# A four-layer graph network on one core: edges counted in 50 target ranges instead of 10 tiles, first attention's value products in groups of tiles

## The chip, the core and the metric

One Trainium2 chip, one core. The metric is the device time of one execution in microseconds (us). Engines: PE (TensorE) multiplies matrices, PEld is its weight load, DVE (VectorE) and ACT (ScalarE) work elementwise, POOL (GpSimd) does little here, SP (SyncE) issues most of the DMAs. Engines run their own instruction streams and meet at semaphores.

## The reference, cut to what matters

1250 nodes with 512 features and 20000 edges (`src`, `dst`, sorted by `dst`) pass through four graph layers. The change touches the edge counts, which every layer uses, and the attention of layer 0.

```
def _L0_gnn_ref(h, W, a, base_w, spline_w, edge_index):
    HW = h @ W
    row, col = (edge_index[0], edge_index[1])
    s = HW @ a[:OUT_F, 0]
    t = HW @ a[OUT_F:, 0]
    e = jax.nn.leaky_relu(s[row] + t[col], negative_slope=ALPHA)
    m = jax.ops.segment_max(e, row, num_segments=N_NODES)
    ex = jnp.exp(e - m[row])
    den = jax.ops.segment_sum(ex, row, num_segments=N_NODES)
    att = ex / den[row]
    agg = jax.ops.segment_sum(att[:, None] * h[col], row, num_segments=N_NODES)
    grid = _grid()
    basis = _b_splines(agg, grid)
    out = jax.nn.silu(agg) @ base_w.T + jnp.einsum('nip,oip->no', basis, spline_w)
    return out
```

## The kernel before, in words

**Dense counts.** The kernel turns the edge list into a dense 1250x1250 matrix of counts and works with dense attention after that. The 20000 edges lie as 160 chunks of 125 edges. For each of ten tiles of 125 targets (`d`) DVE makes, for each chunk that may hold edges of the tile, two one-hot matrices (`one_hot`, L954 and L955): 125 edges x 1250 sources, and 125 edges x 125 targets. PE multiplies them into three PSUM banks (`count`, L1391, three matmuls of 512, 512 and 226 columns). One such chunk for one tile is called a **visit** here. Chunks are taken in batches of four (`U = 4`); which batches a tile needs stands in a small table that DVE computes from the edges (L919 to L949), so the loop over batches (`Fori`, L966 on DVE, L1431 on PE) has a trip count read from it (L960, L961, L1425).

**Around the counting.** ACT copies a counted tile to SBUF (`copy_counts`, L607) into one of three buffers `ct`; SP writes it to `count_t_dram` (L407, L408, in parts of 112 and 13 rows). PE transposes the tile (L1419), and ACT takes the result twice (L628 as counts, L629 as logarithm). Between the visits PE also computes the row of target scores `t_row` (item "t", three pieces, L1410) and the column of source scores `s08` (item "s", L1414, 80 instructions). PE works through one list of items in order; ACT through the matching list.

**First attention.** When all items are taken, DVE prepares each tile `t` of ten (`prepare`: L992, L993, L997), ACT exponentiates (L649), DVE divides (`divide`: L982, L984, L986), PE transposes the probabilities (`turn_p`, L1448, ten transposes into psB), ACT places them (`place0`, L655), PE multiplies them with X (`multiply0`, L1467, 40 matmuls of 125 columns, 80 instructions since f32 takes two), ACT takes the result to OT (`take0`, L659).

**Spline stage and the rest.** From OT the spline layer is built: ACT and DVE make `basis` n, PE multiplies it with spline weights n (L1545, 17 us of PE for each n), which SP loads into three slots `pslot`. The first three weights are loaded as soon as the counts are written. Then SP writes the masks, waits for them, and reads the transposed counts back (L431, L432: 20 DMAs). The later stages (second attention, graph convolution, four transformer blocks with dense masked attention) are the same before and after.

## Time and profile before

| | |
|---|---|
| median of 3 runs | 2749.73 us (2749.22 to 2753.62) |
| the profiled execution | 2754.73 us, span 2752.4 us, mean granted TensorE clock 0.98 |
| busy share of the span | PE 97%, PEld 61%, DVE 58%, ACT 40%, POOL 4% |
| chain that ended last | PE 89%, DVE 4%, ACT 3%, issue 3%, DMA 1% |
| DMA | 262.41 MB, mean 95 GB/s |

The profile comes from one execution. A share of busy time is an average over stages: whether PE, DVE or a queue ends a stage last is read stage by stage.

### The profile page before, as it was taken

To read this page: it belongs to the slowest core of one execution; us is meant where nothing else is said; L and a number is where in the kernel's file an instruction comes from. 1 tells how busy PE (TensorE), PEld (TensorE's weight loads), DVE (VectorE), ACT (ScalarE), POOL (GpSimd) and SP (SyncE) were. 2 spreads that over 40 slices of the span, in tenths; PEclk is the share of its full clock that TensorE was granted. 3 is DMA by queue.
4 is the path that set the end of the run, shared out by engine and by line. 5 is a ranking of instruction groups with operands and counts; after the bars stand their busy time and mean duration, and the time that the engine had idled before them with its cause. 6 is when DMAs were issued, how large, how long until landed. Compare 5 with 4: busy or idle time off the path is not lost.

```text
span 2752.4 us, 39645 instructions
## 1 busy us (share of the span) xinstructions
PE 2658.4 (97%) x15785; PEld 1670.7 (61%) x15785; DVE 1594.6 (58%) x2637; ACT 1109.1 (40%) x1482; POOL 115.0 (4%) x95
## 2 busy tenths in 40 slices
PE   8989999998999799999999999999999999999998
PEld 5769544458977544666644666644566644566654
DVE  8674686637999544645445544454544554454553
ACT  2233454426988622544311544311534411444411
POOL 0000000001000001000010100010100010100010
PEclk9989999998999899999999999999999999999999
DMA  5243211101122302656502655602656601665702
GB/s 167 73 156 108 60 61 61 61 33 39 32 59 63 94 31 59 168 139 153 121 18 67 164 134 135 149 18 57 147 139 139 166 18 31 153 142 136 185 1 75
DMA packets 181131, 262.41 MB, mean 95 GB/s; under 512 B 27627, under 2 KB 130282, under 8 KB 178528
## 3 DMA queue, kind: packets, MB, share of 16 engines
q1 hardware_dynamic: 180141, 258.87, 36.4%
q8 instruction: 122, 2.00, 0.3%
q10 hardware_dynamic: 816, 1.12, 0.1%
q14 instruction: 52, 0.43, 0.1%
HBM read 225.49 MB, written 34.44 MB: 94 GB/s over the span
## 4 chain that ended last, share of the span: by engine, by line
PE 89%; DVE 4%; ACT 3%; issue 3%; DMA 1%; DVEq 0%; SPq 0%; ACTq 0%
PE psA L1761 12%; PE psC L1778 7%; PE psB L1805 7%; PE psB L1798 5%; PE psB L1778 5%; PE psD L1734 5%; PE psC L1734 5%; PE psB L1545 3%; PE psA L1545 3%; PE psC L1872 2%; PE psB L1593 2%; PE psD L1872 2%; PE psC L1545 2%; PE psD L1545 2%; PE psB L1391 2%
## 5 line engine op out<-in xcount | busy, mean ns | idle before, releaser
L855 ACT ACTIVATE MP<-MP,cols 125x1250 f32<-125x1250 f32 x160 | 214.1, 1338 | 426.3 <-DVE cols L1277 426.3
L1778 PE MATMUL psC<-MP 32*128 32x320 f32 (+1 forms) x1280 | 371.7, 439 | 6.6 <-DVE MP L1289 6.6
L1778 PE MATMUL psD<-MP 32*128 32x320 f32 (+1 forms) x1280 | 371.7, 439 | 0.0
L1778 PE MATMUL psB<-MP 32*128 32x290 f32 (+3 forms) x2560 | 371.7, 429 | 0.0
L1778 PEld LDWEIGHTS psB<-MP 32*128 32x128 f32 (+1 forms) x2560 | 293.3, 187 | 12.0 <-issue 0.3
L1289 DVE STREAM_TRANSPOSE MP<-MP 128x1280 f32<-128x1280 f32 x160 | 241.4, 1509 | 60.6 <-PE psB L1778 60.6
L1778 PEld LDWEIGHTS psC<-MP 32*128 32x128 f32 (+1 forms) x1280 | 234.2, 188 | 53.5 <-issue 19.6
L1277 DVE CUSTOM_DVE_ANT_0 MP<-psA,OT 125x1250 f32<-125x1250 f32 x107 | 156.2, 1460 | 182.6 <-PE psA L1761 177.5
L860 ACT ACTIVATE MP<-MP,cols 125x1250 f32<-125x1250 f32 x160 | 214.0, 1338 | 89.7 <-DVE cols L1282 89.7
L1778 PEld LDWEIGHTS psD<-MP 32*128 32x128 f32 (+1 forms) x1280 | 234.2, 188 | 0.0
L1805 PE MATMUL psB<-XT,WS 128*128 128x512 f32 (+1 forms) x576 | 216.3, 518 | 4.0 <-ACT MP L850 4.0
L1761 PE MATMUL psA<-QK 128*125 128x512 f32 (+1 forms) x480 | 184.0, 518 | 4.9 <-DVE cols L1277 2.6
L1761 PE MATMUL psA<-MP 128*125 128x512 f32 (+1 forms) x480 | 184.4, 519 | 3.3 <-DVE cols L1277 3.0
L595 POOL TENSOR_TENSOR X<-X,bias 125x512 f32<-125x512 f32 x80 | 100.1, 1271 | 1942.1 <-DVE MP L1241 1219.5
L1805 PEld LDWEIGHTS psB<-XT,WS 128*128 128x128 f32 x576 | 105.9, 189 | 86.7 <-issue 79.7
L1798 PEld LDWEIGHTS psB<-WS,XT 128*128 128x128 f32 (+1 forms) x1280 | 149.7, 189 | 12.8 <-issue 12.3
L1798 PE MATMUL psB<-WS,XT 128*128 128x128 f32 (+1 forms) x1280 | 155.9, 277 | 0.0
L834 ACT ACTIVATE cols<-moments,eps 125x1 f32<-125x1 f32 x90 | 26.5, 295 | 309.1 <-DVE moments L1224 309.1
L1761 PEld LDWEIGHTS psA<-QK 128*125 128x125 f32 x480 | 86.2, 187 | 105.5 <-issue 96.9
L1734 PE MATMUL psC<-WS,OT 128*125 128x512 f32 x320 | 144.6, 594 | 4.1 <-DVE OT L1310 4.1
L1761 PEld LDWEIGHTS psA<-MP 128*125 128x125 f32 x480 | 85.1, 187 | 100.5 <-issue 94.4
L1734 PE MATMUL psD<-WS,OT 128*125 128x512 f32 x320 | 143.9, 592 | 0.0
(310 smaller groups left out, 4463.3 us busy)
## 6 DMA issues: line engine op xcount, KB each, us to landing
OT<-mask_dram SPq DMA_DIRECT2D x107, 546.9 KB
MP<-mask_dram SPq DMA_DIRECT2D x53, 546.9 KB
MP<-value_dram SPq DMA_DIRECT2D x192, 128.0 KB, 4.5
MP<-in_spline_w SPq DMA_DIRECT2D x18, 1024.0 KB, 5.0
MP<-value_dram SPq DMA_DIRECT2D x64, 256.0 KB, 7.4
WS<-in_m_w SPq DMA_DIRECT2D x8, 1024.0 KB, 9.6
OT<-mask_dram SPq DMA_DIRECT2D x107, 63.5 KB
value_dram<-VH SPq DMA_DIRECT2D x48, 128.0 KB, 2.9
```

The lines of the kernel that those rows point to most:

```text
L595: pool.tensor_tensor(X[0:TP, t, :], X[0:TP, t, :], bias3[0:TP, :], ALU.add).then_inc(bias3_added, 1)
L855: act.activation(p, p, ACT.Exp, bias=own(shift2, i), scale=-1.0, accum_out=own(den2, i)).then_inc(exped, 1)
L860: act.activation(p, p, ACT.Copy, scale=own(inv2, i)).then_inc(prob_ready, 1)
L1277: dve.tensor_tensor_reduce(strip_p[i % 2][0:TP, 0:N], psA[0:TP, 0:N], mask_slot[i % 3][0:TP, :], -1.0, NO_ROW, ALU.add, ALU.min, own(shift ...
L1289: dve.transpose(turned_at(n, t), strip_p[i % 2].rearrange("p (c x) -> p c x", x=128)).then_inc(turned, 1)
L1545: mm = pe.matmul(bank, basis[n % 3][:, c, TP * i:TP * (i + 1)], pslot[n % 3][:, c, :], start=(k == 0 and c == 0), stop=(k == NB - 1 and c ...
L1734: mm = pe.matmul(acc[t % 2][0:TP, :], tile_of(OT, f, t), w[:, f, :], start=(f == 0), stop=(f == FC - 1))
L1761: mm = pe.matmul(psA[0:TP, c0:c0 + w0], q[:, TP * t:TP * (t + 1)], k[:, c0:c0 + w0], start=True, stop=True)
L1778: mm = pe.matmul(strip_ps[a_][:, 0:T * w], values4[32 * a_:32 * a_ + rows, block, :], p_t[32 * a_:32 * a_ + rows, :, c, 32 * k:32 * k + w] ...
L1798: mm = pe.matmul(piece_ps[0:nodes.stop - nodes.start, DH * k:DH * (k + 1)], XT[:, f, nodes], wslot[2][:, f, DH * h:DH * (h + 1)], start=(f ...
L1805: mm = pe.matmul(piece_ps[:, 0:w0], wslot[s][:, f, DH * (h + 1):DH * (h + 2)], XT[:, f, c0:c0 + w0], start=(f == 0), stop=(f == FC - 1))
L1872: mm = pe.matmul(acc[k % 2][:, 0:w0], wslot[1][:, f, 128 * o:128 * (o + 1)], XT[:, f, c0:c0 + w0], start=(f == 0), stop=(f == FC - 1))
```

## The change

**Counting.** The targets are cut into 50 windows of 25, handled in 25 pairs, and the sources into five parts of 250. A target one-hot now has 125 columns that mean (part of the source, target within the window), by a key `2048*part + dst`; the source one-hot has 250 columns (source within its part). One matmul of 250 columns makes the visit. Each window has three visits written out ("heads", in two sets of slots by `w % 2`) and a loop of at least one more visit, which uses a single slot (`loop_src`, `loop_key`; `loop_used` lets DVE write it again). The table holds first chunk, trip count and a running sum for each window; its 30 numbers for ten windows are read at once (`LOADED = 10`). It is computed from extra inputs (`edge_rows`, `window`) in another way, with PE transposes.

**Around it.** ACT copies a pair of windows (500 columns), item "b" transposes it in four matmuls; `s08` is no longer computed by PE item "s" but comes as row 127 of `t_row`, by a store and a load of 1250 single numbers. The counts are written for each pair; the counts for reading by source five times in all. Reading back the transposed counts takes 50 DMAs of 25 partitions.

**First attention.** The value products are made in groups of 1, 2, 4 and 3 tiles, so that the matmuls have 125, 250, 500 and 375 columns; the transposes of later tiles stand between them, the last four results are taken by ACT within the spline stage, and DVE divides tile 0 before it finishes tile 1. Spline weights 1 and 2 now wait for the last product (`acc_ready`), since group 3's operand lies in their slots.

```diff
-U = 4
-EB = EC // U
+PARTS, QW = 5, N // 5
+DW = TP // PARTS
+WINDOWS = N // DW
+PAIRS = WINDOWS // 2
+HEADS_W = 3
+PAD = 4
+LOADED = 10
+ER = EC // 2
+KEY = 2048
...
+GROUPS0 = ((0, 1), (1, 3), (3, 7), (7, T))
+TURNS0 = {1: (1,), 2: (2,), 4: (3,), 5: (4,), 6: (5,), 7: (6,), 8: (7,), 9: (8,), 10: (9,)}
...
+        pt0 = [v.rearrange("p (j c) -> p j c", j=T) for v in
+               (VH[:, 0:N], WS[:, 0:2 * N], XT[:, :, :].rearrange("p c n -> p (c n)"), PT[:, 2048:2048 + 3 * N])]
...
+        ROW_AT = {3: 0, 6: 1, 9: 2}
+
+        def items_after(p):
+
+            return ([("t", ROW_AT[p])] if p in ROW_AT else []) + ([("b", p - 1)] if p else [])
...
+                if p == max(ROW_AT) + 1:
+                    sp.wait_ge(item_taken, p + 2)
+                    sp.dma_start(rows_dram[0:1, :], t_row[127:128, :]).then_inc(s_in, 16)
+                if p == max(ROW_AT) + 2:
+                    sp.wait_ge(s_in, 16)
+                    sp.dma_start(s08[0:TP, :], rows_dram[0].rearrange("(t p) -> p t", p=TP), allow_slow_non_contiguous=True).then_inc(s_in, 16)
+                if p >= 6 and p % 5 == 1:
+                    g = p // 5 - 1
+                    sp.wait_ge(cb_copied, 5 * (g + 1))
+                    rows_out(count_dram[:, :, 2 * TP * g:2 * TP * (g + 1)].rearrange("j p c -> p j c"),
+                             PT[:, 1500 + 2500 * (g % 2):4000 + 2500 * (g % 2)].rearrange("p (j c) -> p j c", j=T), cb_out[g % 2])
...
+            sp.dma_start(pslot[0], a["spline_w"][0]).then_inc(w_in[0], 16)
...
-                sp.dma_start(M[0:112, t, :], count_t_dram[t][0:112]).then_inc(ct_in, 16)
-                sp.dma_start(M[112:TP, t, :], count_t_dram[t][112:TP]).then_inc(ct_in, 16)
-            for n in range(3, 2 * NB):
-                sp.wait_ge(basis_used, n - 2)
+                for k in range(TP // DW):
+                    p, half = divmod(t * (TP // DW) + k, 2)
+                    sp.dma_start(M[DW * k:DW * (k + 1), t, :].rearrange("d (r q) -> d r q", r=PARTS),
+                                 count_t_dram[p][:, QW * half:QW * (half + 1)].rearrange("(r d) q -> d r q", r=PARTS)).then_inc(ct_in, 16)
+            for n in range(1, 2 * NB):
+                if n == 1:
+                    sp.wait_ge(acc_ready, A1)
+                if n >= 3:
+                    sp.wait_ge(basis_used, n - 2)
                 sp.dma_start(pslot[n % 3], a["spline_w"][n % NB]).then_inc(w_in[n % 3], 16)
...
+            def copy_counts(p):
+                act.wait_ge(head_used, 2 * HEADS_W * (p + 1))
+                if p >= R:
+                    act.wait_ge(ct_out[p % R], 32 * (p // R))
+                act.activation(ct[p % R][0:TP, :], bank_A[p % 3][0:TP, 0:2 * QW], ACT.Copy).then_inc(ct_copied, 1)
...
-                if t >= 2:
-                    act.wait_ge(acc_ready, t - 1)
-                act.activation(pt0[t % 2][0:TP, :, :], blocks_B[0:TP, :, 0:TP], ACT.Copy).then_inc(placed, 1)
-
-            def take0(t):
...
+            for k in range(FC * 3):
+                take0(k)
+                for t in TURNS0.get(k, ()):
+                    place0(t)
+                    if t + 2 < T:
+                        exponent0(t + 2)
...
+                if n == 2:
+                    take0(A1 - 2)
...
-            for d in range(T):
-                first_b = dve.value_load(table[0:1, d:d + 1], min_val=0, max_val=EB - 2)
-                batches = dve.value_load(table[0:1, T + d:T + d + 1], min_val=2, max_val=EB)
-                for u in range(U):
-                    if d:
-                        dve.wait_ge(hot_used[d - 1], before * U + (u + 1))
-                    one_hot(d, first_b * U + u, u)
-                with dve.Fori(1, batches) as r:
-                    b = nc.s_assert_within(first_b + r, 0, EB - 1, skip_runtime_bounds_check_because="first + batches is at most EB by construction")
-                    for u in range(U):
-                        dve.wait_ge(hot_used[d], r * U + (u + 1))
-                        one_hot(d, b * U + u, u)
-                before = batches
...
+            def one_hot(w, chunk, src_slot, key_slot):
+                dve.tensor_scalar(src_slot, iota16[0:TP, :], src_q[0:TP, bass.ds(chunk, 1)], None, ALU.is_equal)
+                return dve.tensor_scalar(key_slot, key16[0:TP, :], float(DW * w), edge_key[0:TP, bass.ds(chunk, 1)], ALU.add, ALU.is_equal)
+
+            def head(w, k, chunk):
+                if w >= 2:
+                    dve.wait_ge(head_used, HEADS_W * (w - 2) + k + 1)
+                one_hot(w, chunk, head_src[0:TP, w % 2, k, :], head_key[0:TP, w % 2, k, 0:TP]).then_inc(head_ready, 1)
+
+            for w in range(WINDOWS):
+                if w % LOADED == 0:
+                    _, loaded = nc.values_load_multi_w_load_instructions(table[0:1, 3 * w:3 * (w + LOADED)], engines=[mybir.EngineType.DVE])
+                chunk, extras, before = loaded[3 * (w % LOADED):3 * (w % LOADED) + 3]
+                chunk = nc.s_assert_within(chunk, 0, EC - 1, skip_runtime_bounds_check_because="the table holds at most EC - 1 as first")
+                before = nc.s_assert_within(before, 0, EC * WINDOWS)
+                extras = nc.s_assert_within(extras, 1, EC, skip_runtime_bounds_check_because="the table holds 1 to EC as extra")
+                head(w, 0, chunk)
+                with dve.Fori(0, extras) as r:
+                    dve.wait_ge(loop_used, before + r + 1)
+                    b = nc.s_assert_within(chunk + r + 1, 0, EC + PAD - 1, skip_runtime_bounds_check_because="first + extra + 2 is below 164 by construction")
+                    one_hot(w, b, loop_src[0:TP, :], loop_key[0:TP, 0:TP]).then_inc(loop_ready, 1)
+                for k in range(1, HEADS_W):
+                    b = nc.s_assert_within(chunk + extras + k, 0, EC + PAD - 1, skip_runtime_bounds_check_because="first + extra + 2 is below 164 by construction")
+                    head(w, k, b)
 
...
+            raw(0)
+            masked(0)
+            raw(1)
+            divide(0)
+            masked(1)
+            raw(2)
+            masked(2)
+            for t in range(1, T):
                 divide(t)
                 if t + 2 < T:
-                    prepare(t + 2)
+                    raw(t + 2)
...
-            for d in range(T):
-                if d >= 2:
-                    pe.wait_ge(ct_copied, d - 1)
-                batches = pe.value_load(table[0:1, T + d:T + d + 1], min_val=2, max_val=EB)
-                for u in range(U):
-                    pe.wait_ge(hot_ready[d], u + 1)
-                    count(d, u, u == 0).then_inc(hot_used[d], 1)
-                for what in items_after_first_batch(d):
...
+            def count_head(w, k):
+                pe.wait_ge(head_ready, HEADS_W * w + k + 1)
+                bank = bank_A[w // 2 % 3][0:TP, QW * (w % 2):QW * (w % 2 + 1)]
+                pe.matmul(bank, head_key[0:TP, w % 2, k, 0:TP], head_src[0:TP, w % 2, k, :],
+                          start=(k == 0), stop=(k == HEADS_W - 1)).then_inc(head_used, 1)
+
+            for w in range(WINDOWS):
+                if w % 2 == 0 and w >= 6:
+                    pe.wait_ge(ct_copied, w // 2 - 2)
+                if w % LOADED == 0:
+                    _, loaded = nc.values_load_multi_w_load_instructions(table[0:1, 3 * w:3 * (w + LOADED)], engines=[mybir.EngineType.PE])
+                _, extras, before = loaded[3 * (w % LOADED):3 * (w % LOADED) + 3]
+                before = nc.s_assert_within(before, 0, EC * WINDOWS)
+                extras = nc.s_assert_within(extras, 1, EC, skip_runtime_bounds_check_because="the table holds 1 to EC as extra")
+                count_head(w, 0)
+                with pe.Fori(0, extras) as r:
+                    pe.wait_ge(loop_ready, before + r + 1)
+                    bank = bank_A[w // 2 % 3][0:TP, QW * (w % 2):QW * (w % 2 + 1)]
+                    pe.matmul(bank, loop_key[0:TP, 0:TP], loop_src[0:TP, :], start=False, stop=False).then_inc(loop_used, 1)
+                for k in range(1, HEADS_W):
+                    count_head(w, k)
+                if w % 2:
+                    for what in items_after(w // 2):
+                        do_item(what)
+            do_item(("b", PAIRS - 1))
 
             def turn_p(i):
 
...
-            def multiply0(t):
-                pe.wait_ge(placed, t + 1)
-                if t >= 2:
-                    pe.wait_ge(acc_taken, t - 1)
-                for c in range(FC):
-                    for j in range(T):
-                        mm = pe.matmul(acc[t % 2][:, TP * c:TP * (c + 1)], X[0:TP, j, 128 * c:128 * (c + 1)], pt0[t % 2][0:TP, j, :], start=(j == 0), stop=(j == T - 1))
...
+                g, c = divmod(k, FC)
+                t0, t1 = GROUPS0[g]
+                if c == 0:
+                    pe.wait_ge(placed, t1)
+                if k >= 2:
+                    pe.wait_ge(acc_taken, k - 1)
+                for j in range(T):
+                    mm = pe.matmul(acc[k % 2][:, 0:TP * (t1 - t0)], X[0:TP, j, 128 * c:128 * (c + 1)], pt0[g][0:TP, j, :], start=(j == 0), stop=(j == T - 1))
                 mm.then_inc(acc_ready, 1)
...
+            turn_p(0)
+            for k in range(A1):
+                multiply0(k)
+                for t in TURNS0.get(k, ()):
                     turn_p(t)
...
```

DVE in the counting: the first two of four visits in a loop turn before (`ISA` rows are register operations, OT holds the one-hots), and now a window down to the end of its loop; two more visits follow.

```order
L966 UNCONDITIONAL_BRANCH
L966 ISA
L954 ISA [waits hot_used1]
L954 TENSOR_SCALAR OT<-VH,WS 125x1250
L955 ISA
L955 TENSOR_SCALAR OT<-VH,WS 125x125
L969 REGISTER_ALU
L954 ISA [waits hot_used1]
L954 TENSOR_SCALAR OT<-VH,WS 125x1250
L955 ISA
L955 TENSOR_SCALAR OT<-VH,WS 125x125
```

```order
L1003 ISA x2
L990 ISA [waits head_used]
L990 TENSOR_SCALAR OT<-VH,WS 125x250
L991 ISA
L991 TENSOR_SCALAR OT<-VH,WS 125x125
L1006 UNCONDITIONAL_BRANCH
L1006 ISA
L990 ISA [waits loop_used]
L990 TENSOR_SCALAR OT<-VH,WS 125x250
L991 ISA
L991 TENSOR_SCALAR OT<-VH,WS 125x125
L1006 REGISTER_ALU
L1006 COMPARE_AND_BRANCH
```

Every window now passes one loop (entry, one or more turns, exit) and two register rows of its own; the wide one-hot has 250 columns instead of 1250, the narrow one keeps 125.

PE at the start of the first attention, before and now (psB takes the transposes, psC and psD the products).

```order
L1448 MATMUL psB<-ident_sb,MP 125x125 [waits prob_ready,x_in]
L1448 MATMUL psB<-ident_sb,MP 125x125 x9
L1448 MATMUL psB<-ident_sb,MP 125x125 [waits placed,prob_ready]
L1448 MATMUL psB<-ident_sb,MP 125x125 x9
L1467 MATMUL psC<-WS,X 128x125 [waits placed]
L1467 MATMUL psC<-WS,X 128x125 x39
```

```order
L1500 MATMUL psB<-ident_sb,MP 125x125 [waits prob_ready,x_in]
L1500 MATMUL psB<-ident_sb,MP 125x125 x9
L1521 MATMUL psC<-VH,X 128x125 [waits placed]
L1521 MATMUL psC<-VH,X 128x125 x9
L1521 MATMUL psD<-VH,X 128x125 x10
L1500 MATMUL psB<-ident_sb,MP 125x125 [waits placed,prob_ready]
L1500 MATMUL psB<-ident_sb,MP 125x125 x9
L1521 MATMUL psC<-VH,X 128x125 [waits acc_taken]
```

The first product no longer stands behind the transposes of tile 1; these stand between its second and third quarter.

## Rows read from the trace of the kernel before

**Rows 1.** Page, part 1: busy time, share, instructions.
```profile
PE 2658.4 (97%) x15785; PEld 1670.7 (61%) x15785; DVE 1594.6 (58%) x2637; ACT 1109.1 (40%) x1482; POOL 115.0 (4%) x95
```

**Rows 2.** Chain of waits, 0 to 320 us: start, us, engine, what.
```profile
16.83 8.41 PE psA L1391 x33
...
70.69 3.70 PE psD L1410 x8
...
119.93 13.08 PE psD L1414 x80
...
174.43 1.52 DVE MP L992
...
184.59 1.43 DVE MP L992
...
190.26 2.46 PE psB L1448 x10
...
203.20 1.09 PE psB L1448 x10
...
283.40 8.93 PE psD L1467 x80
292.33 10.30 PE psA L1545 x24
```

**Rows 3.** Groups by line, 0 to 190 us: busy us, mean ns, idle before, releasers.
```profile
L954 DVE TENSOR_SCALAR OT<-VH,WS 125x1250 bf16<-125x1250 int16 x196 | 106.4, 543 | 29.6 <-PE psB L1391 19.3 <-PE psA L1391 8.5 <-issue 1.8
...
L629 ACT ACTIVATE MP<-psC,tiny 125x500 f32<-125x500 f32 (+1 forms) x17 | 10.2, 601 | 0.0
```

**Rows 4.** Timeline of DVE in the counting: start, us, instruction.
```profile
29.58 0.54 DVE L954 TENSOR_SCALAR OT<-VH,WS 125x1250 bf16<-125x1250 int16 x1
30.04 0.25 DVE L955 TENSOR_SCALAR OT<-VH,WS 125x125 bf16<-125x125 int16 x1
30.20 0.54 DVE L954 TENSOR_SCALAR OT<-VH,WS 125x1250 bf16<-125x1250 int16 x1
```

**Rows 5.** Chain of waits, 24 to 31 us, pieces on DVE's sequencer.
```profile
27.96 0.06 DVEq L954
...
28.09 0.06 DVEq L955
```

**Rows 6.** L966 and L960 on DVE's sequencer: count, duration ns min/median/max.
```profile
L966 DVEq FUSED_REGOPS  x39: 70/70/70, 16.3 to 163.2; - x39
L966 DVEq ALU_OP  x39: 40/40/40, 21.4 to 165.1; - x39
L966 DVEq COMPARE_BRANCH  x39: 50/56/67, 21.5 to 165.2; - x39
...
L960 DVEq TENSOR_LOAD <-table x10: 300/304/549, 13.6 to 155.1; - x10
L960 DVEq FUSED_REGOPS  x10: 190/190/206, 14.1 to 155.4; - x10
```

**Rows 7.** Windows: busy us of engines, granted clock, DMA share, GB/s.
```profile
125.00:130.00 5.00, 5.00 (x26) 5.00 (x25) 0.00 (x0) 0.00 (x0) 0.00 (x0) 0.50 0.00 0
...
150.00:155.00 5.00, 5.00 (x26) 2.62 (x24) 5.00 (x18) 0.00 (x0) 0.00 (x0) 1.00 0.30 74
```

**Rows 8.** Timeline of SP's DMA issues, 0 to 35 us.
```profile
14.30 14.23 SPq L400 DMA_DIRECT2D bv_all<-in_b_skip  x1
...
33.08 1.79 SPq L404 DMA_DIRECT2D WS<-in_W_gatT  x1
34.91 0.50 SPq L407 DMA_DIRECT2D count_t_dram<-MP  x1
```

**Rows 9.** DMA view, 0 to 300 us: issues, KB, us to landing.
```profile
WS<-in_W_gatT SPq DMA_DIRECT2D x1, 1024.0 KB, 14.9
```

**Rows 10.** Windows, DMA share and GB/s at the end of the line.
```profile
18.00:22.00 4.00, 4.00 (x13) 2.41 (x12) 2.85 (x8) 0.34 (x2) 0.00 (x0) 1.00 0.33 130
...
265.00:270.00 5.00, 5.00 (x48) 5.00 (x47) 1.19 (x3) 1.40 (x3) 0.00 (x0) 1.00 1.02 263
```

More of the change, by code:

```diff
@@ L149, in program @@
         a_dst = sb("a_dst", [128, T, H1])
-        table = sb("table", [1, 2 * T], I32)
         a16 = VH[:, 1024:1024 + T * 2 * H1].rearrange("p (t k) -> p t k", t=T)
@@ new lines, in program @@
+        edge_i = WS[:, 0:2 * EC].bitcast(I32)
+        rows_i = WS[0:ER, 400:400 + 2 * TP].bitcast(I32).rearrange("p (g k) -> p g k", g=2)
+        src_f = WS[:, 800:800 + EC]
+        dst_f = WS[:, 1000:1000 + EC]
+        part_f = WS[:, 1200:1200 + EC]
+        src_q = WS[:, 1400:1400 + EC + PAD]
+        edge_key = WS[:, 1600:1600 + EC + PAD]
+        window = WS[:, 1800:1800 + 2 * WINDOWS + 4]
+        row_max, row_min, row_low = (WS[0:ER, 1920 + 2 * i:1922 + 2 * i] for i in range(3))
+        reaches = WS[0:ER, 1940:1940 + 4 * WINDOWS].rearrange("p (k w) -> p k w", k=4)
@@ L1377, in _ @@
         def _(pe):
-            for d in range(T):
-                pe.sem_inc(hot_used[d], U)
-            pe.wait_ge(graph_dve, 7 + T)
-            pe.matmul(psC[0:1, 0:T * EB], ones_bf[0:TP, 0:1], in_batch[0:TP, :], start=True, stop=True).then_inc(memb_sum, 1)
+            pe.sem_inc(loop_used, 1)
+            pe.wait_ge(ident_in, 16)
+            pe.wait_ge(graph_dve, 15)
+            for k in range(4):
+                mm = pe.transpose(psC[0:WINDOWS, ER * k:ER * (k + 1)], holds[:, k, :], ident[0:ER, 0:ER])
+            mm.then_inc(table_turned, 1)
+            pe.wait_ge(graph_dve, 25)
+            each = psC[0:1, 2 * EC:2 * EC + 3 * WINDOWS].rearrange("p (w k) -> p k w", k=3)
+            pe.matmul(each[:, 0, :], first, ident[0:WINDOWS, 0:WINDOWS], start=True, stop=True)
+            pe.matmul(each[:, 1, :], extra, ident[0:WINDOWS, 0:WINDOWS], start=True, stop=True)
+            pe.matmul(each[:, 2, :], extra, window[0:WINDOWS, WINDOWS + 4:], start=True, stop=True).then_inc(table_turned, 1)
             pe.wait_ge(w0_in, 32)
@@ L1386, in _ @@
             mm.then_inc(u_ready, 1)
-            pe.wait_ge(table_ready, 2)
-            def count(d, u, first):
-                for c, w in COLS:
-                    mm = pe.matmul(count_ps[d % 2][0:TP, c:c + w], one_dst[0:TP, u, :], one_src[0:TP, u, c:c + w], start=first, stop=False)
-                return mm
+            pe.wait_ge(table_ready, 1)
             item = [0]
@@ L1407, in do_item @@
                 if what[0] == "t":
+                    pe.wait_ge(xt_in, 16)
                     c0, w0 = COLS[what[1]]
                     for f in range(FC):
[L1410 to L1419 removed]
@@ L1440, in _ @@
-            for what in LAST_ITEMS:
-                do_item(what)
+                        mm = pe.matmul(bank[:, 0:w0], u_wide[:, f, :], XT[:, f, c0:c0 + w0], start=(f == 0), stop=(f == FC - 1))
+                else:
+                    p = what[1]
+                    blocks = bank[0:TP, 0:2 * QW].rearrange("p (h r w c) -> p h w r c", h=2, r=PARTS, w=2)
+                    pe.wait_ge(ct_copied, p + 1)
+                    for w in range(2):
+                        for h in range(2):
+                            mm = pe.transpose(blocks[:, h, w, :, :], ct[p % R][0:TP, QW * w + TP * h:QW * w + TP * (h + 1)], ident[0:TP, 0:TP])
```

305 lines of the change are left out of this document (135 added, 170 removed).

## The prediction, made before the change ran

> **What bounds the kernel now.** The page gives PE 97% of the span [rows 1], but that is a mean over stages; everything that changes lies before 292.3 us, where the spline stage begins [rows 2]. So I read the chain of waits there first. It shows the first visit on PE at 16.8, the end of the counting at 174.4 (DVE's L992, its first work on the attention), the first product at 192.7 (190.26 + 2.46) and the spline stage at 292.3. After that PE is busy without a gap and nothing is changed, so the gain is what 292.3 becomes earlier, unless spline weights come late.
>
> In the counting the chain names PE, yet the groups by line show both sides: 196 visits, DVE idle 27.8 us before them for PE and busy the rest [rows 3]. The timeline shows why DVE paces it where it is not stopped: the wide one-hot starts 0.46 us before the narrow one, the narrow one 0.16 before the next, 0.62 us a visit [rows 4]. Three PE items stop it: the score pieces (3.70 each for the wide two) and item "s" (13.08) [rows 2]. In the attention PE paces from 192.7: 8.93 of products and 1.09 of transposes a tile [rows 2].
>
> **Visits.** Counted over the reference's own edges, the old batches make 196 visits, as in the trace, and the new windows 208: 42 windows of four and 8 of five (one more loop turn). There are not fewer visits; each must be cheaper.
>
> **One window on DVE.** The step of 0.46 for 1250 columns and 0.16 for 125 make 0.264 ns a column and 0.127 fixed, so a 250-column one-hot takes 0.19, a visit 0.35, four 1.41 us. The sequencer may be slower. The chain shows it issuing one register operation with its instruction in 0.13 (27.96 to 28.09) [rows 5], so a visit 0.26 and four 1.05. The window's own pair of register rows is a bounds check like L960's, 0.19 + 0.02 and pauses: 0.28. The loop's pieces last 0.07, 0.04 and 0.06 [rows 6] plus a move; with the jumps' pauses, which no row isolates, I take 0.5 (at least 0.2, the pieces alone; at most 0.9, if each jump waits like a table read). Sum 1.83; reading the table once in ten windows adds 0.3 to 0.55 [rows 6], so 1.9 a window. Bounds: 1.5, if the sequencer hides behind the engine, and 3.2, if the two never overlap.
>
> **The counting step by step.**
> - Start. PE's 32 small matmuls end at 16.8 and the first visit follows [rows 2]. They now stand behind four transposes and three small matmuls of the new table, which I put 1.3 us later: 18.1. Bounds 0 to +4: the chain of small DVE steps is about as long as the old one. DVE is then 1.5 windows ahead, where the single loop slot stops it.
> - 48.5 windows x 1.9 = 92.2. Eight further loop turns x 0.95 (two one-hots 0.35, PE's matmul and the two crossings 0.6, since the slot is single) = 7.6.
> - Score pieces. PE is blocked 3.7 at full clock, 7.4 at half. DVE can run on 2.5 us. PE now streams 250 columns about every 0.45 us, a quarter of the time. The trace has a stretch with PE always "busy" on one-column matmuls whose granted clock was 0.50 (1.2 GHz), and one of wide matmuls at 1.00 (2.4 GHz) [rows 7]. I take half clock for a piece's first part, 5.6 us plus 1.0 of transposes, so 4 lost twice and 2 for the narrow piece: 10. Bounds 4 (full clock throughout) and 15 (half throughout). The Trainium skill ("TensorE: Matmul & The Clock Gate", Part 1: The HAM clock gate) says that the share of pulses the array gets follows how busy it has been lately; that speaks for the half clock here and against the change, and by it the sum keeps the 10, not the 4.
> - Write-out. ACT may copy pair 3 only when pair 0 is written. SP first issues a write at 34.9, behind a 14.2 us stand at bv_all and behind W_gatT [rows 8], and W_gatT needs 14.9 us to land [rows 9], 48.0. I put pair 0's landing at 46. ACT then copies pair 3 and takes the score piece by 47.7; PE meanwhile stands before pair 3's transposes, which it would reach at 42.6 at most with DVE ahead: 6 us lost (0 if the queue is empty at 37, 9 if it lands at 50). Before, three buffers of a whole tile each lasted past it.
> - Item "s", 13.08 of PE, goes; its replacement by two DMAs has some 50 us until it is needed. Without that cover it would cost the landing time of two transfers, a few us.
> - ACT's three passes of 500 columns a pair, 0.6 each [rows 3], make 1.8 against DVE's 3.8, so they hide.
> - End: copy, transposes, two takes of the last pair, 3.1 instead of 8 for a tile.
>
> 18.1 + 92.2 + 7.6 + 10 + 6 + 3.1 = 137.0, against 174.4: 37.4 us earlier.
>
> **First attention.** DVE needs 5.67 a tile (184.59 to 190.26, next tile's L992 to this one's probabilities) [rows 2]. Before, tile 0's division ended when tile 2's L992 began, 10.2 after the counting; now it moves ahead of tile 1's last pass (about 1.6): first transposes at +8.6, 2.46 long as in the row, placed in 1.2 (1250 columns, two of L629's passes), first product at +12.4 instead of +18.3. Then PE: 2.2 a quarter (first one 4.2, half clock), the transposes of tiles 1 and 2 ready at +15.9 and +21.6, group 1 from +25.5. Products: 80 instructions in 8.93 are 112 ns each for 125 columns; the 512-column ones of the spline take 10.30/24 = 429, 0.838 ns a column [rows 2]. So groups of 250, 500, 375 columns need 16.8, 33.5, 25.1 = 75.4 instead of 9 x 8.93 = 80.4. Loads hide, as they do in the spline row. With seven transposes of 1.09 (tiles 3 to 9) and 1.4 for placing tile 6 before group 2, the last product ends at about +110; before, 292.3 - 174.4 = 117.9. Gain 7.9. Bounds 3 (waits for placement at each group) and 11 (clock up at once). The four late results wait in ACT's spline order; the first (piece 12) is taken at +92, the third at +104, all before PE needs the bank, so nothing.
>
> **Reading back the counts.** 50 DMAs of 25 partitions, 6.25 MB, are issued once the masks are out, about +57 (194 us). How fast such a DMA runs no row shows. X, whose 125 partitions go in one DMA, moved at a third of the engines' share and 130 GB/s; the same counts in parts of 112 and 13 rows at 1.02 and 263 [rows 10]. At 130: 48 us, until 242. Spline weights 1 are issued at 247, land by 255, and are needed at 264: 9 us of cover, cost 0. The nearest row is X, and I take it. The Trainium skill ("DMA: Bandwidth & Descriptors", Why a DMA increments its semaphore by 16 and not by 1) has the number of engines as the largest up to 16 that divides both sides' slowest dimension: 5 for 125 and for 25, 16 for 112. The trace agrees for X and for 112; the rule speaks against the change, and by it 130 GB/s is the most.
>
> **Sum.** 37.4 + 7.9 = 45.3 us off the profiled execution's 2754.7: 2709.4. It stands 5.0 above the median, so I forecast a median of 2704.4, say 2705.
>
> **Rivals.**
> - A, faster: DVE's sequencer runs far enough ahead that the engine sets the pace, 1.5 a window. 48.5 x 0.4 = 19 more: 2685. For it: jumps cost nothing visible in the old loop. Against: there one jump stood against 2.5 us of engine work, here against 1.4.
> - B, handshakes: the single loop slot or PE's jumps add 0.4 to each window, 19 us: 2724. For it: one slot and a stop for each window. Against: the slot is free again some 1.8 us later.
> - C, weights late: the read-back's 1000-byte pieces run slower than X's 2048-byte ones. At 80 GB/s it ends at 272 and weights 1, landing at 279, come 15 us late: 2719. If a piece costs the same at half the size, 65 GB/s, the loss is 33: 2737. It costs from about 100 GB/s down. Against it: the cover of 9 us.
> - D, slower than before: DVE's sequencer does not run ahead across a loop's jump and its checks, so issue and work add up in each window: 1.83 + 1.41 = 3.24, 48.5 x 1.34 = 65 more: 2770. It decides from 2.83 us a window. Against it: the old sequencer stood a visit ahead of the engine [rows 4, 5].
> - E: the counting gains as said, but loads bound the wider products or group waits eat the 7.9: 2712.
>
> **How the numbers follow.** Forecast 0.58, A 0.12, B 0.10, C 0.10, D 0.04, E 0.06. The range 2687 to 2726 takes the forecast with its bounds (start, clock, write-out), E, most of B and C and part of A. A measurement of this kernel tells 0.2%, 5.5 us, from no change. Only D gives a longer time; the same time would need D about halfway. Faster 0.95, same 0.01, slower 0.04.
>
> **What would show it.** Right: DVE's window period 1.8 to 2.0 us with pauses that end in "issue"; the last take of ACT at about 137; one stop of PE near 40 to 48 behind ACT's copy of pair 3; granted clock 0.5 in much of the counting; products of 209, 419 and 314 ns an instruction; spline stage from about 247 with no wait for weights 1. Wrong: a window over 2.3 us, a PE wait on spline weights, or a wait of ACT on write-outs later in the counting, which I have put at nothing.

## The result, and the profile after

The changed kernel takes 2740.14 us (median of 20 runs, 2732.56 to 2752.52), the kernel before in the same comparison 2754.24. The ratio is 0.9952 with a 95% interval of 0.9939 to 0.9964: faster, by 13 us (the medians lie 14 apart). The prediction had the direction, and its time, 2705, and its range, 2687 to 2726, were too low.

The profiled execution spans 2737.9 us. Page of the changed kernel, the part to set beside [rows 1]:

```profile
span 2737.9 us, 37866 instructions
## 1 busy us (share of the span) xinstructions
PE 2609.4 (95%) x14824; PEld 1597.3 (58%) x14824; DVE 1556.7 (57%) x2662; ACT 1111.0 (41%) x1492; POOL 113.2 (4%) x96
```

PE has 49 us less to do than before, and the span is 14.5 us shorter: PE now waits more. Where it does, the chain of waits of the changed kernel tells (start, us, what), beside [rows 2]:

```profile
39.38 12.64 DMA count_t_dram<-MP
...
52.10 0.59 ACT MP L627
...
53.72 1.20 PE psC L1466 x4
54.92 6.89 issue
61.81 0.47 PE psA L1472
...
100.20 0.27 DVE OT L990
...
102.01 0.27 DVE OT L990
...
103.82 0.27 DVE OT L990
...
109.25 0.27 DVE OT L990
...
109.69 7.20 issue
...
166.20 1.52 DVE MP L1033
...
178.72 4.63 PE psC L1521 x20
183.35 2.62 PE psD L1521 x20
...
187.06 2.23 PE psC L1521 x20
...
215.20 8.65 PE psC L1521 x20
...
243.90 8.39 PE psD L1521 x20
252.28 6.32 PE psC L1521 x20
...
277.54 10.30 PE psA L1599 x24
```

Three things are to be seen. The windows follow each other on DVE every 1.81 us (100.20, 102.01, 103.82), as forecast. The counting ends at 166.2, not at 137.0, which is 8.2 us before the old 174.4; and the first attention takes 111.3 us from there (forecast 110, before 117.9). The spline stage begins at 277.5, 14.8 us earlier, and the span is 14.5 us shorter, so the gain is made before that point. And the counting has two stretches of 7 us for which the chain names neither an engine's work nor a transfer: "issue" at 54.92 and at 109.69.

What lies in those stretches is not in the groups of busy work, since register instructions don't count as busy. Asked by source line, the trace shows it (count, duration ns min/median/max, first and last start us): L1000 is the read of 30 table values into VectorE's registers, once in ten windows, L1479 the same on TensorE.

```profile
L1000 DVEq TENSOR_LOAD <-WS x5: 2315/2572/7672, 11.5 to 139.5; - x5
L1479 PEldq TENSOR_LOAD <-WS x5: 2628/2821/7743, 15.0 to 140.0; - x5
```

The same question for short stretches gives VectorE's reads of windows 10, 20, 30 and 40 one by one:

```profile
L1000 DVEq TENSOR_LOAD <-WS x1: 7672/7672/7672, 40.9 to 40.9; - x1
L1000 DVEq TENSOR_LOAD <-WS x1: 2318/2318/2318, 86.4 to 86.4; - x1
L1000 DVEq TENSOR_LOAD <-WS x1: 7516/7516/7516, 109.3 to 109.3; - x1
L1000 DVEq TENSOR_LOAD <-WS x1: 2315/2315/2315, 139.5 to 139.5; - x1
```

The prediction put such a read at 0.3 to 0.55 us, the price of the old single values [rows 6]. It costs 2.3 us in two of the places and 7.5 to 7.7 in the two others. The whole table starts at byte 10000 of its row; the groups of windows 10 and 30 start at bytes 10120 and 10360, 8 past a multiple of 16, the groups of 0, 20 and 40 on one. That is the first suspicion to test.

The second stop is the write-out. The table of waits from 15 to 180 us (engine, line, waited for: us in total, times, longest):

```profile
ACT MP L627 <- DMA count_t_dram<-MP: 21.4, 1, 21.4
...
PE psC L1466 <- ACT QK L640: 12.1, 1, 12.1
```

and SyncE's issues (start, us), beside [rows 8]:

```profile
15.41 14.21 SPq L409 DMA_DIRECT2D bv_all<-in_b_skip  x1
...
34.49 0.60 SPq L413 DMA_DIRECT2D WS<-in_W_gatT  x1
35.13 4.20 SPq L416 DMA_DIRECT2D count_t_dram<-MP  x1
```

Pair 0 lands at 52.0, where 46 was forecast. ACT's copy of pair 3 waits for it, PE waits 12.1 us behind ACT's score copy (forecast 6), and then PE begins its own slow read of the table, so it multiplies again only at 61.8.

### The profile page after: what moved, and what is told of

The parts are those of the page before. It is cut to its first block, busy times and chain, and to the rows that moved or that the text cites. A ratio compares the mean times of both kernels' runs of the same rounds, so it can differ in the third digit from the quotient of the medians.

```text
span 2737.9 us, 37866 instructions
## 1 busy us (share of the span) xinstructions
PE 2609.4 (95%) x14824; PEld 1597.3 (58%) x14824; DVE 1556.7 (57%) x2662; ACT 1111.0 (41%) x1492; POOL 113.2 (4%) x96
## 3 DMA queue, kind: packets, MB, share of 16 engines
q10 hardware_dynamic: 816, 1.12, 0.1%
## 4 chain that ended last, share of the span: by engine, by line
PE 86%; DVE 4%; issue 4%; ACT 3%; SPq 1%; DMA 1%; DVEq 0%; ACTq 0%
PE psA L1815 12%; PE psC L1832 7%; PE psB L1859 7%; PE psB L1852 5%; PE psB L1832 5%; PE psD L1788 5%; PE psC L1788 5%; PE psB L1599 3%; PE psA L1599 3%; PE psC L1926 2%; PE psB L1647 2%; PE psD L1926 2%; PE psC L1599 2%; PE psD L1599 2%; PE psC L1521 2%
## 5 line engine op out<-in xcount | busy, mean ns | idle before, releaser
L1832 PEld LDWEIGHTS psB<-MP 32*128 32x128 f32 (+1 forms) x2560 | 292.2, 186 | 11.7
L1852 PEld LDWEIGHTS psB<-WS,XT 128*128 128x128 f32 (+1 forms) x1280 | 149.8, 189 | 12.6 <-issue 12.3
L1788 PE MATMUL psD<-WS,OT 128*125 128x512 f32 x320 | 143.9, 592 | 0.0
```

The source lines that it names most:

```text
L1788: mm = pe.matmul(acc[t % 2][0:TP, :], tile_of(OT, f, t), w[:, f, :], start=(f == 0), stop=(f == FC - 1))
L1832: mm = pe.matmul(strip_ps[a_][:, 0:T * w], values4[32 * a_:32 * a_ + rows, block, :], p_t[32 * a_:32 * a_ + rows, :, c, 32 * k:32 * k + w] ...
L1852: mm = pe.matmul(piece_ps[0:nodes.stop - nodes.start, DH * k:DH * (k + 1)], XT[:, f, nodes], wslot[2][:, f, DH * h:DH * (h + 1)], start=(f ...
```

## The experiments

Times are ratios of each kernel to the kernel before in the same comparison. For the stages I read two marks of the chain: the first instruction of the attention on DVE (end of the counting; before 174.4, changed kernel 166.2) and the first 24 spline products (before 292.3, changed 277.5). They are sharper than the span, because what follows them moves by itself: the profiled `e3_split` below begins its spline stage 28.4 us earlier than before and spans 18.2 less, `e4_attention_alone` begins it 7.0 earlier and spans 18.5 less. In the later chain of an execution stand waits for loads of masks, in different places and numbers; the kernel before has two,

```profile
1749.52 9.05 DMA OT<-mask_dram
...
2169.97 8.65 DMA OT<-mask_dram
```

and its runs in this comparison spread over 15 us. No experiment here looked into these waits. The marks come from one execution of each kernel; the two kernels that are the same below differ in them by 1.4 and 1.7 us.

**The start address of the table groups.** `e1_aligned` gives each group of ten windows 32 columns instead of 30, so that all five start on a multiple of 16 bytes:

```diff
-        table = WS[0:1, 2500:2500 + 3 * WINDOWS].bitcast(I32)
+        table = WS[0:1, 2500:2500 + 32 * (WINDOWS // LOADED)].bitcast(I32)
...
-  table[0:1, 3 * w:3 * (w + LOADED)]
+  table[0:1, 32 * (w // LOADED):32 * (w // LOADED) + 3 * LOADED]
```

> The changed kernel, with each group of 30 table values moved to start at a multiple of 32 values (128 bytes) in SBUF; before, the groups of windows 10 and 30 started 8 bytes past a multiple of 16 and those of windows 0, 20 and 40 on one. Theory (the start address sets what a read of 30 values costs): all five reads take 2.3 to 2.6 us on VectorE and 2.6 to 2.9 us on TensorE, the two of 7.5 to 7.7 us are gone, and the time falls by about 10 us (5 at window 10, 5 at window 30) against the changed kernel, to a ratio of about 0.9915 against the kernel before. Rival (the reads of windows 10 and 30 are slow for what else runs then, such as transfers or the fetching of instructions): the slow reads stay at windows 10 and 30 and the time stays where the change has it, ratio 0.995.

(The groups lie 128 bytes apart, but the first starts at byte 10000, so what they share is a start on a multiple of 16, not of 128.)

Measured: ratio 0.9895 (0.9865 to 0.9925), the counting ends at 155.1, 11.1 us earlier, the spline stage begins 11.0 earlier. The two reads of over 7 us are gone (VectorE's line; the longest, 3.2 us, is window 30's):

```profile
L1000 DVEq TENSOR_LOAD <-WS x5: 2312/2328/3217, 11.0 to 128.4; - x5
```

`e2_shifted` moves the whole table by 8 bytes instead:

```diff
-        table = WS[0:1, 2500:2500 + 3 * WINDOWS].bitcast(I32)
+        table = WS[0:1, 2502:2502 + 3 * WINDOWS].bitcast(I32)
```

> The changed kernel with the whole table moved by 8 bytes. Theory (start address): the slow reads (7.5 to 7.7 us) are now those of windows 0, 20 and 40, and windows 10 and 30 take 2.3 to 2.8 us; the time against the changed kernel is about 5 us more at windows 20 and 40 each and 5 us less at 10 and 30 each, so about as long, up to 5 us longer through window 0, ratio 0.995 to 0.998 against the kernel before. Rival (another cause at these moments): the slow reads stay at windows 10 and 30, ratio 0.995.

Measured: 0.9941 (0.9922 to 0.9961), the counting ends at 164.9. Window 10's read and window 20's, in this order:

```profile
L1000 DVEq TENSOR_LOAD <-WS x1: 2991/2991/2991, 45.0 to 45.0; - x1
L1000 DVEq TENSOR_LOAD <-WS x1: 7199/7199/7199, 80.3 to 80.3; - x1
```

The pattern has turned over: windows 0, 20 and 40 take 7.1 to 7.3, windows 10 and 30 take 3.0 and 3.4. The code and the values are the same and the moments nearly so, while slow and fast have changed places; so the start address is the cause. The third kernel of this kind, `e10_four_bytes`, moves the spaced groups by one column of 4 bytes; it also holds the split loads of a later part, so it is read against the kernel with both edits (`e5_both`), and it ran once:

```diff
-        table = WS[0:1, 2500:2500 + 32 * (WINDOWS // LOADED)].bitcast(I32)
+        table = WS[0:1, 2501:2501 + 32 * (WINDOWS // LOADED)].bitcast(I32)
```

> The kernel with both edits (table groups at a multiple of 128 bytes apart, starting loads in two parts), with every group moved by 4 bytes. The groups seen so far started either on a multiple of 16 bytes (a read of 30 values 2.3 to 2.6 us where little is transferred) or 8 bytes past one (7.1 to 7.7). Theory (only a start on a multiple of 16 is read fast): all five reads take 7 to 8 us and the counting ends some 25 us later than the 143.9 of the kernel with both edits. Rival (it is 8 bytes past that is slow, for example because a boundary falls in the middle of the group): reads of 2.3 to 3.6 us and no change.

```profile
L1002 DVEq TENSOR_LOAD <-WS x5: 6982/7224/7710, 10.8 to 135.2; - x5
```

All five are slow, and the counting ends at 166.9, 22.9 us later than the same kernel with its groups on multiples of 16. An offset of 4 bytes costs the same as one of 8: 30 values take on average 0.24 us each there, and 0.077 each from a multiple of 16 at the best. Offsets of 12 bytes weren't tried.

**What the length of a read costs.** Both kernels below also hold the split loads, and are read against the kernel with both edits (`e5_both`), whose counting ends at 143.9. `e6_fifteen`:

```diff
-LOADED = 10
+LOADED = 5
...
-  table[0:1, 32 * (w // LOADED):32 * (w // LOADED) + 3 * LOADED]
+  table[0:1, 16 * (w // LOADED):16 * (w // LOADED) + 3 * LOADED]
```

> As the run with both edits, but the table is read five windows at a time (15 values, each group at a multiple of 64 bytes), so ten reads instead of five. Theory P (an aligned read fetches 16 bytes in 0.29 us: 2.32 us is 8 fetches for 30 values): 15 values take 4 fetches, 1.16 us, and the sum of all reads and the time stay as with 30. Rival Q (a fixed cost of about 2 us for a read of many values, little for each value): 15 values take 2.1 us or more, and the counting ends 5 x 2 = 10 us later, ratio higher by 0.003 to 0.004.

`e7_three`:

```diff
-LOADED = 10
+LOADED = 1
...
-  table[0:1, 32 * (w // LOADED):32 * (w // LOADED) + 3 * LOADED]
+  table[0:1, 4 * (w // LOADED):4 * (w // LOADED) + 3 * LOADED]
```

> As the run with both edits, but each window reads its own three values, at a multiple of 16 bytes: fifty reads. Theory P (16 bytes for each fetch): a read takes 0.3 us (0.25 to 0.45), fifty make 15 us against 11.6 for five of 30, so the counting ends 3 to 4 us later, or less if the short reads hide behind what VectorE has queued. Theory R (0.077 us for each value, no matter how they lie in 16 bytes): 0.23 us each, 11.5 us in sum, no difference. Rival Q (fixed cost of 2 us for each read): fifty reads make 100 us and the counting ends 90 us later, ratio 1.02.

VectorE's lines of the two, fifteen values ten times, then three values fifty times:

```profile
L1002 DVEq TENSOR_LOAD <-WS x10: 1537/1672/4805, 10.8 to 134.1; - x10
```

```profile
L1002 DVEq TENSOR_LOAD <-WS x50: 743/748/3090, 10.1 to 171.9; - x50
```

Undisturbed, 3 values take 0.75 us, 15 take 1.54, 30 take 2.31. All three models put ahead miss: by P fifteen values would take 1.16 and three 0.3, by R three would take 0.23, by Q 2 us. What fits the three is a fixed part of about 0.6 us and 0.05 to 0.07 for each value; the single values of [rows 6], at 0.30, lie under that line. In sum VectorE spends 13.2 us on five reads, 24.9 on ten and 47.3 on fifty. The counting ends at 143.9, 152.5 and 178.7: 8.5 us later with ten reads that take 11.7 more, 34.7 later with fifty that take 34.1 more. So little of a read hides, and reading per window, with ratio 0.9996 (0.9981 to 1.0011), gives away the gain of the change and of both edits with it. The run of ten stands at 0.9908 (0.9878 to 0.9938).

Some reads of the fifteens took 4.0 to 4.8 us though all groups lay on a multiple of 16. `e11_writes_later` asks whether the transfers of the moment do that:

```diff
-                if p >= 6 and p % 5 == 1:
+                if p >= 7 and (p % 5 == 2 or p == PAIRS + 1):
```

> The kernel that reads 15 values at a time, with the large write-outs of the counts (1.1 MB from SBUF, every fifth pair of windows) issued one pair later. In that kernel the reads at windows 15, 35 and 45 took 4.0, 4.5 and 4.8 us on VectorE with the DMA engines 0.8 to 0.93 busy, window 25's 2.1 at 0.46, and the six others 1.54 at 0.08 or less. Theory (a read of registers from SBUF is slowed by the transfers at that moment): the reads at windows 15, 35 and 45 fall to 1.5 to 2, and whichever read now lies in a write-out is slow instead; every read over 2 us stands in a stretch with a DMA share over 0.4. Rival (it is the place in the table or in the code): windows 15, 35 and 45 stay at 4.0 to 4.8 whatever is transferred.

Windows of the trace around the reads at windows 15, 35 and 45 with the write-outs as they were (stretch, busy times, granted clock, DMA share, GB/s):

```profile
54.20:58.20 4.00, 4.00 (x14) 2.04 (x14) 0.31 (x2) 0.55 (x2) 0.00 (x0) 0.90 0.82 248
...
106.60:111.00 4.40, 0.85 (x3) 0.36 (x2) 0.33 (x2) 0.00 (x0) 0.00 (x0) 0.50 0.94 277
...
134.10:138.90 4.80, 0.91 (x3) 0.36 (x2) 0.39 (x3) 0.00 (x0) 0.00 (x0) 0.50 0.90 262
```

and the same three reads with the write-outs a pair later:

```profile
L1002 DVEq TENSOR_LOAD <-WS x1: 2028/2028/2028, 54.3 to 54.3; - x1
L1002 DVEq TENSOR_LOAD <-WS x1: 1543/1543/1543, 109.2 to 109.2; - x1
L1002 DVEq TENSOR_LOAD <-WS x1: 1541/1541/1541, 133.9 to 133.9; - x1
```

They fall to 2.0, 1.5 and 1.5 us, all ten take 17.6 us instead of 24.9, and the counting ends 3.5 us earlier, at 148.9 (one execution). The slow ones are now those at windows 25 and 30 (2.15 and 2.33 at shares of 0.52 and 0.53). So a read is slowed by the write-outs that run beside it. The expectation was too simple in one point: window 15's 2.03 stands at 0.38, and window 5's read took 1.54 at a share of 1.12, in a stretch when the traffic was mostly the loads of the start. The share alone isn't the measure; whether the direction of the transfer is, wasn't tried.

**SyncE's stand at the starting loads.** `e3_split` cuts the three loads of 125 rows:

```diff
-  sp.dma_start(X[0:TP, :, :], ...).then_inc(x_in, 16)
-  sp.dma_start(bv_all[0:TP, :], a["b_skip"].partition_broadcast(TP)).then_inc(bias_in, 16)
-  sp.dma_start(bias3[0:TP, :], a["L2_b"].partition_broadcast(TP)).then_inc(bias_in, 16)
+  for lo, hi in ((0, 112), (112, TP)):
+      sp.dma_start(X[lo:hi, :, :], x_rows[lo:hi]).then_inc(x_in, 16)
+      sp.dma_start(bv_all[lo:hi, :], a["b_skip"].partition_broadcast(hi - lo)).then_inc(bias_in, 16)
+      sp.dma_start(bias3[lo:hi, :], a["L2_b"].partition_broadcast(hi - lo)).then_inc(bias_in, 16)
```

> The changed kernel with the three loads of 125 rows at the start (X, and the two biases of one row broadcast to 125) each cut into 112 rows and 13 rows. Theory (SyncE's issue of the broadcast bias holds the queue for 14.2 us, because the 125-row loads lie on few of the DMA engines, and the write-out of the first pair of tiles lands at 52.0 for that): the 14.2 us issue falls to a few us, the first pair lands by about 35, ScalarE's wait of 21.4 us for it and TensorE's stop of 12 us are gone, and the time falls by 9 to 12 us, ratio 0.991 to 0.992 against the kernel before. Rival 1 (the write-out is slow itself, 12.6 us from issue to landing, by its own form): ScalarE still waits 10 us or more and the time falls by 4 us or less. Rival 2 (the stop is only moved: VectorE's score piece or the counting are as late as they were): the write-out lands early and the time stays within 0.1% of the changed kernel, ratio 0.995.

Measured: 0.9912 (0.9886 to 0.9938); the counting ends at 153.0, 13.2 us earlier, the spline stage begins 13.6 earlier. SyncE's issue of the broadcast bias:

```profile
15.20 0.59 SPq L411 DMA_DIRECT2D bv_all<-in_b_skip  x1
```

and the longest wait that is left on the write-out:

```profile
ACT MP L629 <- DMA count_t_dram<-MP: 7.5, 1, 7.5
```

The wait of ACT falls from 21.4 to 7.5 us and PE's stop of 12.1 is gone from the table of waits. How fast the loads run is seen in the changed kernel from 18 to 22 us, where the DMA share is 0.33 with 125 GB/s, and in `e3_split` from 20 to 28, with 1.08 and 253:

```profile
18.00:22.00 4.00, 3.90 (x15) 2.47 (x14) 2.29 (x11) 2.09 (x7) 0.00 (x0) 1.00 0.33 125
...
20.00:28.00 8.00, 7.86 (x23) 3.99 (x24) 7.60 (x37) 3.78 (x7) 0.00 (x0) 1.00 1.08 253
```

The Trainium skill ("DMA: Bandwidth & Descriptors", Why a DMA increments its semaphore by 16 and not by 1) has a transfer run on the largest number of engines up to 16 that divides the slowest dimension of both sides, which is 5 for 125 rows and 16 for 112. These two rows agree with it. The prediction used that rule for the read-back alone, where it cost nothing. The edit splits X and the two broadcasts together; which of them holds the queue no run took apart.

The control is the same edit in the kernel before:

> The kernel before with the starting loads of 125 rows cut into 112 and 13 rows, nothing else. Theory (the long stand at the broadcast bias is in both kernels and costs only the changed one, whose transposed counts leave by pairs through three buffers, while before they had a whole tile each): the issue falls from 14.2 us to a few here too, and the time stays: 0.999 to 1.001. Rival (the stand costs the kernel before as well, through the first write-outs or the attention's weights): the time falls by 5 us or more, ratio 0.998 or less.

SyncE's issue of the broadcast bias falls from 14.2 to 0.6 us here too. Measured: 0.9996 (0.9983 to 1.0009), no difference. The stand is old; only the changed kernel, whose transposed counts leave by pairs through three small buffers, has work that waits behind it.

**Both, and again.** `e5_both` and `e12_both_again` are one kernel: the diff of `e1_aligned` and that of `e3_split` together.

> The changed kernel with both edits of the first two runs that gained: table groups that start at a multiple of 128 bytes, and the three loads of 125 rows in parts of 112 and 13. Theory (the two losses are separate stalls of the same chain, so they add up): the first attention starts 11 + 13 us earlier than in the changed kernel, at 142 to 144 instead of 166.2, the spline stage at 253 to 255 instead of 277.5, and the ratio against the kernel before is 0.986 to 0.988. Rival (they overlap: with the slow read of window 10 gone, something else, such as the score pieces or the XT load, holds the counting there): the attention starts at 148 or later, ratio 0.989 or more.

> The kernel with both edits once more, word for word, in five rounds, for a narrower interval: the run of three rounds gave 0.9871 (0.9831 to 0.9911), with the attention 30.5 us earlier than before and the spline stage 36.9 us earlier. If the whole of that reaches the end, 36.9 of 2752 us, the ratio is 0.9866; if the later stages give some back, as one profiled execution suggests (10 us), 0.990.

Measured: 0.9871 (0.9831 to 0.9911) and, for the same kernel again, 0.9881 (0.9865 to 0.9898). That lies between the two ratios put ahead: of the 35 us by which the spline stage begins earlier here, some 33 reach the end. The counting ends at 143.9 and 145.4, the spline stage begins at 255.4 and 257.1. The two stalls add up: 11.1 + 13.2 = 24.3 us apart, 22.3 and 20.9 together. It has the lowest ratio of the study, some 33 us less than the kernel before and 20 less than the change as it was made; against `e1_aligned`, whose interval overlaps with it, its counting ends 10 to 11 us earlier.

**The score pieces.** `e8_short_scores`:

```diff
-  for f in range(FC):
-      mm = pe.matmul(bank[:, 0:w0], u_wide[:, f, :], XT[:, f, c0:c0 + w0], start=(f == 0), stop=(f == FC - 1))
+  for f in range(1):
+      mm = pe.matmul(bank[:, 0:w0], u_wide[:, f, :], XT[:, f, c0:c0 + w0], start=True, stop=True)
```

The kernel leaves out features 128 to 511 of that product, so its results are not the reference's.

> The changed kernel in which the three pieces of the attention scores multiply only the first 128 of the 512 features (one matmul of four in the first form), which leaves out three quarters of that product. The prediction put 10 us on these pieces. Theory (they stop the counting because TensorE is one chain with it, at the half clock that the trace shows): the pieces take 1 to 2 us in place of 5.7, 4 and 3, VectorE's waits of 4.1, 4.8 and 1.6 us behind them fall below 1.5 each, and the counting ends 5 to 9 us earlier, ratio 0.992 to 0.993. Rival (they are hidden, and the waits beside them come from the late write-out and the table reads): under 2 us, ratio 0.9945 to 0.9955.

Measured: 0.9919 (0.9897 to 0.9942), an interval that touches that of the changed kernel; the counting ends at 160.9, 5.3 us earlier. In the changed kernel DVE waits 4.1 and 4.8 us behind the two wide pieces (idle time in brackets, releaser PE):

```profile
39.98 0.29 DVE L990 TENSOR_SCALAR OT<-VH,WS 125x250 bf16<-125x250 int16 x1 [4.11 <-PE psA L1487]
...
76.85 0.29 DVE L990 TENSOR_SCALAR OT<-VH,WS 125x250 bf16<-125x250 int16 x1 [4.77 <-PE psA L1487]
```

With the short pieces these are 1.3 and 1.0, 6.6 us less, and the third falls by 0.6. Not all of that reaches the end: the write-out lands when it did, so DVE's wait after it, 12.7 us in the changed kernel, is 14.5 here.

**The attention alone.** `e4_attention_alone` is the kernel before with the grouped products:

```diff
+GROUPS0 = ((0, 1), (1, 3), (3, 7), (7, T))
...
-  mm = pe.matmul(acc[t % 2][:, TP * c:TP * (c + 1)], X[0:TP, j, ...], pt0[t % 2][0:TP, j, :], ...)
+  mm = pe.matmul(acc[k % 2][:, 0:TP * (t1 - t0)], X[0:TP, j, ...], pt0[g][0:TP, j, :], ...)
```

> The kernel before, with its counting by tiles, and of the change only the value products of the first attention in groups of 1, 2, 4 and 3 tiles with what they need (the wider buffers, the order of ScalarE's copies, the masks ahead by one turn, the later load of the spline weights). Theory (the two parts of the gain add up, and the attention's is a matter of instructions): the counting ends at 174.4 as before, the spline stage starts 6 to 8 us earlier than the 292.3 of before, and the time falls by 6 to 8 us, ratio 0.9970 to 0.9978. Rival (grouping gains nothing by itself, what is gained is due to the clock, or comes back as a wait for the last groups' copies or the spline weights): within 2 us of before, ratio 0.9993 to 1.0007.

Measured: 0.9977 (0.9962 to 0.9991). The counting ends at 174.3 as before, the spline stage begins at 285.3, 7.0 earlier. Of the gain of the change the attention makes these 7 us and the counting the other 8.

## Why the prediction was right and wrong

- **The step that failed** is "reading the table once in ten windows adds 0.3 to 0.55". The row that it rests on [rows 6] is a read of one value; the change reads 30 with one instruction. In the sum, 1.9 a window in place of 1.83 is 3.4 us for all five. They cost VectorE 22.4 us, and aligned ones still cost about 13. Shown by the runs: 11 us is the start address of two groups, and what is left of a read is hardly hidden. The instruction's shape had to be priced, not its name. The Trainium skill ("Runtime: NRT & Kernel Launch", Instruction fetch mechanics) has about 200 ns a register for loads from HBM even in bulk; the table here lies in SBUF, where the runs show 77 ns a value from a multiple of 16 bytes and 240 otherwise. By the page's figure five reads of 30 values are an estimate of 30 us, where 22.4 were measured.
- **The write-out term** was of the right kind and too small. The prediction named the place, SyncE's 14.2 us stand and ACT's wait behind it, and put pair 0's landing at 46 and the loss at 6. It landed at 52.0 and cost 12.1, past its bound of 9: the write itself took 4.2 us to issue and 12.6 to land. Its removal gains 13.2 us in the changed kernel and 11.2 and 9.7 where the reads are aligned, so the term is 10 to 13 us. What else was missed there: PE's own table read begins only after the stop.
- **The window** was right: 1.81 us measured against a sum of 1.83 without the table, and 208 visits as counted. That also settles rivals A (1.5), B (0.4 more) and D (3.24). Where nothing holds them, the two one-hots start 0.20 and 0.16 us apart, as put (0.19 and 0.16); each is busy for longer, 0.28 and 0.25, since they overlap by about 0.08. One visit in the window runs at that pace (101.64 to 102.00), the three others take 0.47 to 0.50. VectorE's timeline:

```profile
101.64 0.29 DVE L990 TENSOR_SCALAR OT<-VH,WS 125x250 bf16<-125x250 int16 x1
...
102.00 0.28 DVE L990 TENSOR_SCALAR OT<-VH,WS 125x250 bf16<-125x250 int16 x1
...
102.50 0.29 DVE L990 TENSOR_SCALAR OT<-VH,WS 125x250 bf16<-125x250 int16 x1
```

and the chain in the step before 102.50:

```profile
102.39 0.06 DVEq L990
102.45 0.05 issue
102.50 0.08 DVE OT L990
```

Four visits at the engine's pace would be 4 x 0.36 = 1.44; the rest is VectorE's sequencer, as the prediction had it. The pauses between one-hots are small, 0.02 to 0.05 us, so VectorE shows as busy for 8.57 of the 9 us from 100 to 109. How the 1.83 splits into visits, bounds check and loop no run took apart.
- **The start** (first visit at 18.8, forecast 18.1), **the score pieces** (10.5 us of waits of DVE, 4.1 + 4.8 + 1.6, forecast 10) and **the clock** (granted 0.50, the 1.2 GHz level, from 120 to 139 us, 1.00 from 186 to 200) came as put. But the sum adds the first piece's 4 to the write-out's wait, and the landing at 52.0 doesn't move with it, so part of the 10 stands in that wait already.
- **The first attention** took 111.3 for 110. The products of 500 columns take 8.39 to 8.65 a feature quarter, those of 375 6.31: together with the single tile 87.7 us of products. Rival E is out: the part alone gains 7.0.
- **The read-back** ran at 113 GB/s instead of 130, from 222 to 273 us, and ended just before the attention did; no wait of PE on the spline weights appears, so rival C did not come. Nor did a wait of ACT on write-outs later in the counting: the 21.4 is the only one.
- **The starting point.** 2705 was counted down from a median of 2749.7 over three runs; over twenty runs it is 2754.2. So 4.5 of the 35 us between forecast and result are not the change's. The gain was put at 45 us and is 13 to 14.

Taken together: 137.0, less the 6 for a write-out that no longer stops anything, plus 13.2 - 3.4 us for aligned reads over what was put, is 140.8; the kernel with both edits ends its counting at 143.9 and 145.4. So 3 to 5 us are left unexplained. The changed kernel's 166.2 is that, plus the two stalls of 11.1 (the start addresses) and 13.2 (the write-out), with 2.0 to 3.5 of them in common.

## What to carry to other kernels

Price a register read by how many values it takes, where they start and what is being transferred then: where the engine's sequencer sets the pace, as here, most or all of it shows (8.5 of 11.7 us with ten reads, 34.7 for 34.1 with fifty). When buffers that leave by DMA get smaller or fewer, follow the queue that writes them out back to its start, since an old stand in front of it now has someone behind it. And check the busy-work views against "issue": 7 us holes in the chain are instructions too, and the trace names them by their source line.

## What the runs showed of the hardware

- A read of several 4-byte values from SBUF into registers, undisturbed and from a multiple of 16 bytes: 0.75 us for 3, 1.54 for 15, 2.31 for 30 on VectorE; 2.6 to 2.8 for 30 on TensorE. From 4 or 8 bytes past it: 7.0 to 7.7 for 30 on VectorE. Aligned reads of 30 beside transfers took 3.2 us (`e1_aligned`, DMA share 0.54) and 3.6 (`e5_both`, 0.52).
- Write-outs from SBUF beside it stretched a read of 15 values to 4.0 to 4.8 us and a read of 3 to 3.1 (stretch from 98.2 to 101.2 us of the kernel with fifty reads, DMA share 1.00, 299 GB/s).
- One broadcast row to 125 partitions, queued behind a load of 2.5 MB of 125 rows, held SyncE's queue for 14.2 us; with these loads cut into 112 and 13 rows, both parts of the broadcast are issued in about 0.6 us each.
